# A new order of calls in a two-layer gated cross-attention kernel, with idle matmuls placed elsewhere

### Which function is being tuned?

```python
x = x + tanh(g_xattn[0]) * xattn0(layernorm(x), ctx)        # q, k, v, softmax, output product
x = x + tanh(g_ffn[0]) * bitlinear_ffn(layernorm(x))        # weights and activations rounded to few levels, gelu
x = x + tanh(g_xattn[1]) * xattn1(layernorm(x), ctx, ctx)   # the same with biases
x = x + tanh(g_ffn[1]) * mole_ffn(layernorm(x))             # dense product plus gated low-rank experts, relu

def xattn(query, kv, Wq, Wkv, Wc):
    q, k, v = heads(query @ Wq), heads(kv @ Wkv[:, :256]), heads(kv @ Wkv[:, 256:])
    probs = softmax((q * hd ** -0.5) @ k.T)
    return merge(probs @ v) @ Wc
```

### Which lines change?

All four lists of calls are reordered, and the tables of banks and turns with them; each call does what it did. ScalarE starts with `setup()` (a first use of Exp, and three small copies) and takes the eviction `xe(0, 0)` after it. Of the idle matmuls, the 17 at the start stay. The ten later ones are gone (one ahead of `s2(0, 0, 0)`, and 3, 2, 2 and 2 in the second layer's attention). Four new ones stand singly behind four of the first six projection calls of TensorE. The diff is cut here to ScalarE's and VectorE's first calls, TensorE's first calls, and the places of the idle matmuls.

```diff
+            setup()
             xe(0, 0)
-            setup()
             kh(0, 0)
+            qh(0, 0, 1)
+            qh(0, 0, 0)
             kh(0, 1)
-            qh(0, 0, 0)
-            qh(0, 0, 1)
+            qa(0, 0)
             ka(0, 0)
-            qa(0, 0)
             ka(0, 1)
+            ka(0, 2)
             xe(0, 1)
+            wa(0)
+            ve0(1)
+            qh(0, 1, 0)
+            qh(0, 1, 1)
+            wa(1)
             ka(0, 3)
-            qh(0, 1, 1)
...
             setup()
             stats(0, 0)
+            query_rows()
+            aggr(0, 0)
             stats(0, 1)
-            aggr(0, 0)
-            query_rows()
-            aggr(0, 1)
             norm(0, 0)
             unit_rows()
+            kl(0, 0)
+            aggr(0, 1)
+            ql(0, 0, 0)
             norm(0, 1)
-            kl(0, 0)
-            ql(0, 0, 0)
             ql(0, 0, 1)
+            kb(0, 1)
             kl(0, 1)
+            qb(0, 0)
             kb(0, 0)
-            qb(0, 0)
-            kb(0, 1)
-            kb(0, 3)
+            kb(0, 2)
             mx(0, 0, 0)
             mx(0, 0, 1)
-            ql(0, 1, 1)
-            ql(0, 1, 0)
             mx(0, 0, 2)
-            kb(0, 2)
             mx(0, 0, 3)
             mx(0, 0, 4)
+            ql(0, 1, 1)
+            pl(0, 0, 1)
+            ql(0, 1, 0)
...
             pe.wait_ge(idle_set, 1)
             keep_clock(17, 'XT', 0, 0)
             xt(0, 0)
-            k(0, 1, 0)
             k(0, 0, 0)
+            keep_clock(1, 'KSb', 0, 1)
             k(0, 0, 1)
-            k(0, 1, 1)
+            keep_clock(1, 'KSb', 0, 1)
             q(0, 0, 0)
             q(0, 0, 1)
-            ksel_(0, 0)
+            keep_clock(1, 'KSb', 0, 1)
+            k(0, 1, 0)
+            keep_clock(1, 'KSb', 0, 1)
+            k(0, 1, 1)
+            ksel_(0, 1)
             qsel_(0, 0, 0)
             qsel_(0, 0, 1)
-            ksel_(0, 1)
+            ksel_(0, 0)
+            ksel_(0, 2)
+            s1(0, 0, 0)
+            s1(0, 0, 1)
+            xt(0, 1)
+            v(0, 1, 0)
+            s1(0, 0, 2)
+            s1(0, 0, 3)
+            v(0, 1, 1)
+            q(0, 1, 1)
+            s1(0, 0, 4)
+            q(0, 1, 0)
+            mt(0, 0, 0)
+            s1(0, 0, 5)
+            mt(0, 0, 1)
             ksel_(0, 3)
-            s1(0, 0, 0)
-            xt(0, 1)
-            s1(0, 0, 1)
-            q(0, 1, 1)
-            q(0, 1, 0)
-            s1(0, 0, 2)
-            ksel_(0, 2)
-            s1(0, 0, 3)
-            v(0, 1, 0)
-            s1(0, 0, 4)
-            v(0, 1, 1)
             qsel_(0, 1, 0)
-            s1(0, 0, 5)
             qsel_(0, 1, 1)
-            mt(0, 0, 0)
             s1(0, 0, 6)
-            mt(0, 0, 1)
+            s2(0, 0, 0)
+            mt(0, 0, 2)
+            v(0, 0, 0)
             s1(0, 0, 7)
-            v(0, 0, 0)
-            keep_clock(1, 'S2', 0, 0, 0)
-            s2(0, 0, 0)
             s2(0, 0, 1)
             s1(0, 1, 0)
             v(0, 0, 1)
...
             s2(1, 0, 1)
             s1(1, 0, 4)
-            keep_clock(3, 'PV', 1, 0, 0)
             s2(1, 0, 2)
+            pv(1, 0, 0)
...
             qsel_(1, 1, 1)
             mt(1, 0, 3)
-            keep_clock(2, 'S1', 1, 1, 1)
+            s2(1, 0, 4)
             s1(1, 1, 0)
...
+            s1(1, 1, 1)
             s2(1, 0, 6)
-            keep_clock(2, 'MT', 1, 1, 0)
             s1(1, 1, 2)
+            pv(1, 0, 2)
...
-            pv(1, 0, 2)
             s1(1, 1, 4)
-            keep_clock(2, 'S2', 1, 1, 1)
+            s2(1, 1, 0)
+            pv(1, 0, 3)
```

More of the change, by code:

```diff
@@ L38 @@
 BANKS = {
-    ('XT', 0, 0): (6,), ('K', 0, 1): (3,), ('K', 0, 0): (0,), ('Q', 0, 0, 0): (5,), ('Q', 0, 0, 1): (4,),
-    ('KSa', 0, 0): (2,), ('KSb', 0, 0): (0,), ('QSa', 0, 0): (1,), ('QSb', 0, 0): (6,), ('KSa', 0, 1): (7,),
-    ('KSb', 0, 1): (2,), ('KSa', 0, 3): (4,), ('KSb', 0, 3): (5,), ('S1', 0, 0, 0): (0, 1), ('XT', 0, 1): (6,),
[16 rows of a table removed]
-    ('KSa', 1, 3): (1,), ('KSb', 1, 3): (7,), ('Q', 1, 0, 0): (5,), ('Q', 1, 0, 1): (4,), ('KSa', 1, 1): (2,),
-    ('KSb', 1, 1): (3,), ('QSa', 1, 0): (0,), ('QSb', 1, 0): (1,), ('V1', 0): (7,), ('S1', 1, 0, 0): (2, 3),
[17 rows of a table removed]
+    ('XT', 0, 0): (7,), ('K', 0, 0): (3,), ('Q', 0, 0, 0): (4,), ('Q', 0, 0, 1): (6,), ('K', 0, 1): (5,),
+    ('KSa', 0, 1): (7,), ('KSb', 0, 1): (1,), ('QSa', 0, 0): (2,), ('QSb', 0, 0): (3,), ('KSa', 0, 0): (0,),
+    ('KSb', 0, 0): (4,), ('KSa', 0, 2): (6,), ('KSb', 0, 2): (5,), ('S1', 0, 0, 0): (2, 3), ('S1', 0, 0, 1): (0, 1),
+    ('XT', 0, 1): (4,), ('V0', 1): (7,), ('S1', 0, 0, 2): (4, 5), ('S1', 0, 0, 3): (2, 3), ('Q', 0, 1, 1): (6,),
+    ('S1', 0, 0, 4): (0, 1), ('Q', 0, 1, 0): (4,), ('MT', 0, 0, 0): (7,), ('S1', 0, 0, 5): (2, 3), ('MT', 0, 0, 1): (5,),
+    ('KSa', 0, 3): (0,), ('KSb', 0, 3): (6,), ('QSa', 0, 1): (5,), ('QSb', 0, 1): (4,), ('S1', 0, 0, 6): (2, 3),
[12 rows of a table added]
+    ('KSa', 1, 0): (3,), ('KSb', 1, 0): (1,), ('KSa', 1, 3): (7,), ('KSb', 1, 3): (2,), ('V1', 1): (5,), ('XQ', 1): (7,),
+    ('XT', 2, 0): (4,), ('UP', 1, 0): (1,), ('Q', 1, 0, 1): (4,), ('Q', 1, 0, 0): (7,), ('UP', 1, 1): (3,),
+    ('KSa', 1, 2): (0,), ('KSb', 1, 2): (2,), ('QSa', 1, 0): (1,), ('QSb', 1, 0): (7,), ('V1', 0): (4,),
[17 rows of a table added]
 }
@@ L81 @@
         "pv": ((0, 0, 0), (0, 0, 2), (0, 1, 0), (0, 1, 2), (1, 0, 0), (1, 0, 2), (1, 1, 0), (1, 1, 2),),
-        "stats": ((0, 0), (0, 1), (1, 0), (2, 0), (1, 1), (2, 1), (3, 0), (3, 1),),
-        "aggr": ((0, 0), (0, 1), (1, 0), (2, 0), (1, 1), (2, 1), (3, 0), (3, 1),),
-        "norm": ((0, 0), (0, 1), (1, 0), (2, 0), (1, 1), (2, 1), (3, 0), (3, 1),),
+        "stats": ((0, 0), (0, 1), (1, 0), (1, 1), (2, 0), (2, 1), (3, 0), (3, 1),),
+        "aggr": ((0, 0), (0, 1), (1, 0), (1, 1), (2, 0), (2, 1), (3, 0), (3, 1),),
+        "norm": ((0, 0), (0, 1), (1, 0), (1, 1), (2, 0), (2, 1), (3, 0), (3, 1),),
         "kl": ((0, 0), (0, 1), (1, 0), (1, 1),),
[2 rows of a table removed]
[2 rows of a table added]
         "qb": ((0, 0), (0, 1), (1, 0), (1, 1),),
@@ L95 @@
         "wsc": ((),),
-        "rc": ((0, 0, 0), (0, 0, 1), (0, 1, 0), (0, 1, 1), (1, 0, 0), (1, 0, 1), (1, 1, 0), (1, 1, 1),),
-        "nr": ((0, 0, 0), (0, 0, 1), (0, 1, 0), (0, 1, 1), (1, 0, 0), (1, 0, 1), (1, 1, 0), (1, 1, 1),),
+        "rc": ((0, 0, 1), (0, 0, 0), (0, 1, 0), (0, 1, 1), (1, 0, 0), (1, 0, 1), (1, 1, 0), (1, 1, 1),),
+        "nr": ((0, 0, 1), (0, 0, 0), (0, 1, 0), (0, 1, 1), (1, 0, 0), (1, 0, 1), (1, 1, 0), (1, 1, 1),),
         "res": ((0, 0), (0, 1), (1, 0), (1, 1),),
[1 row of a table removed]
         "am": ((0,), (1,),),
@@ L136 @@
         "re": ((0, 0), (0, 1), (1, 0), (1, 1),),
-        "rstd": ((0, 0), (0, 1), (1, 0), (2, 0), (1, 1), (2, 1), (3, 0), (3, 1),),
-        "wq": ((0, 0, 0), (1, 0, 0), (1, 0, 1), (0, 0, 1), (0, 1, 0), (1, 1, 0), (0, 1, 1), (1, 1, 1),),
-        "xb": ((0,), (1,),),
+        "rstd": ((0, 0), (0, 1), (1, 0), (1, 1), (2, 0), (2, 1), (3, 0), (3, 1),),
+        "wq": ((0, 0, 0), (1, 0, 0), (0, 0, 1), (1, 0, 1), (0, 1, 0), (1, 1, 0), (0, 1, 1), (1, 1, 1),),
+        "xb": ((1,), (0,),),
         "brr": ((),),
@@ L356, in _ @@
             rstd(0, 1)
-            bo()
             wq(0, 0, 0)
             wq(1, 0, 0)
+            wq(0, 0, 1)
             wq(1, 0, 1)
-            wq(0, 0, 1)
             wq(0, 1, 0)
             wq(1, 1, 0)
+            bo()
             wq(0, 1, 1)
+            rstd(1, 0)
             wq(1, 1, 1)
-            rstd(1, 0)
+            rstd(1, 1)
             rstd(2, 0)
-            rstd(1, 1)
+            xb(1)
             rstd(2, 1)
             xb(0)
+            rstd(3, 0)
             brr()
-            xb(1)
-            rstd(3, 0)
             rstd(3, 1)
@@ L516, in re @@
                 A.activation(hid[:, t, h * 512:(h + 1) * 512], PS[:, bank("H", t, h), :], ACT.Relu).then_inc(done["re"], 1)
+            setup()
             xe(0, 0)
-            setup()
             kh(0, 0)
+            qh(0, 0, 1)
+            qh(0, 0, 0)
             kh(0, 1)
-            qh(0, 0, 0)
-            qh(0, 0, 1)
+            qa(0, 0)
             ka(0, 0)
-            qa(0, 0)
             ka(0, 1)
+            ka(0, 2)
             xe(0, 1)
-            ka(0, 3)
-            qh(0, 1, 1)
[L530 to L534, removed]
+            wa(0)
[3 more added lines that the diff above has]
+            wa(1)
+            ka(0, 3)
             qa(0, 1)
+            ex(0, 0, 0)
             wa(2)
-            wa(3)
-            ex(0, 0, 0)
-            tgt()
             ex(0, 0, 1)
@@ L542, in _ @@
             ex(0, 0, 2)
+            wa(3)
             ex(0, 0, 3)
             ex(0, 0, 4)
+            tgt()
             ex(0, 0, 5)
@@ L548, in _ @@
             ex(0, 0, 7)
+            ex(0, 1, 0)
             ue(0, 0, 1)
+            ex(0, 1, 1)
+            ex(0, 1, 2)
             ae(0, 0, 0)
             ae(0, 0, 1)
[L552 to L555, removed]
```

(380 more changed lines are left out.)

### What did one profiled run look like?

One profiled execution on the slowest core, in us unless ns is written; L12 is line 12 of the kernel. 1 busy time (PEld: TensorE's weight loads), 2 busy tenths in 40 slices (PEclk: granted clock), 3 DMA queues, 4 the chain that ended last, 5 costly groups with the idle time before them and its releaser, 6 DMA issues.

```text
span 147.9 us, 4040 instructions; the slowest of 8 cores (134.4 to 147.9 us)
## 1 busy us (share of the span) xinstructions
PE 141.6 (96%) x1291; PEld 101.3 (68%) x1291; DVE 90.1 (61%) x196; ACT 75.1 (51%) x128; POOL 23.7 (16%) x33
## 2 busy tenths in 40 slices
PE   4999999999999999999999998999999999999992
PEld 1348566778765856756747676766777789888981
DVE  4618998982675868578899877638663515122031
ACT  0076575858527798835396536253657631211310
POOL 7400000101992000011000098100000100100000
PEclk9998888888888888888888888668888888888888
DMA  2989599300008800000000000000000000000011
GB/s 77 244 196 236 151 340 310 78 4 0 4 0 286 283 2 4 0 2 4 0 0 2 4 0 0 7 0 2 4 0 4 0 4 0 0 4 0 0 35 35
DMA packets 6130, 8.61 MB, mean 58 GB/s; under 512 B 1792, under 2 KB 4224, under 8 KB 5856
## 3 DMA queue, kind: packets, MB, share of 16 engines
q1 hardware_dynamic: 5536, 7.74, 17.9%
q10 hardware_dynamic: 576, 0.62, 1.5%
HBM read 8.10 MB, written 0.26 MB: 57 GB/s over the span
## 4 chain that ended last, share of the span: by engine, by line
PE 95%; issue 2%; ACT 1%; DVE 1%; ACTq 0%; DVEq 0%
PE PS L1168 13%; PE PS L1151 13%; PE PS L1133 9%; PE PS L1086 6%; PE PS L1298 6%; PE PS L1277 6%; PE PS L1048 6%; PE PS L1056 5%; PE PS L1071 4%; PE PS L1120 3%; PE PS L1104 3%; PE PS L1195 3%; PE PS L1142 3%; PE PS L1259 2%; PE PS L1180 2%; PE PS L1242 2%
## 5 line engine op out<-in xcount | busy, mean ns | idle before, releaser
L719 DVE TENSOR_REDUCE mneg<-PS 128x2 f32<-128x1024 f32 x32 | 38.5, 1222 | 9.5 <-PE PS L1133 9.2
L456 ACT ACTIVATE prob<-PS 128x1024 f32<-128x1024 f32 x32 | 31.8, 1022 | 16.7 <-PE PS L1151 16.7
L1151 PEld LDWEIGHTS PS<-QS,KS 64*128 64x128 f32 x256 | 19.7, 221 | 6.6 <-issue 6.2
L1151 PE MATMUL PS<-QS,KS 64*128 64x128 f32 x256 | 21.9, 307 | 0.0
L1168 PE MATMUL PS<-prob,VS 128*32 128x128 f32 x512 | 20.8, 314 | 0.2 <-issue 0.2
L1168 PEld LDWEIGHTS PS<-prob,VS 128*32 128x32 f32 x512 | 15.7, 124 | 3.3 <-issue 2.8
L1133 PE MATMUL PS<-KS,QS 64*128 64x512 f32 x64 | 17.2, 537 | 0.6 <-ACT xqT L480 0.3
L327 POOL TENSOR_TENSOR rs<-rs,mhalf 128x1 f32<-128x1 f32 x8 | 4.8, 594 | 72.8 <-DVE rs L668 72.8
L1133 PEld LDWEIGHTS PS<-KS,QS 64*128 64x128 f32 x64 | 7.1, 211 | 6.8 <-issue 6.0
L1048 PE MATMUL PS<-idle 128*128 128x512 bf16 x27 | 9.3, 486 | 1.9 <-DVE idle L633 1.9
L727 DVE TENSOR_TENSOR QS<-PS,QS 128x256 fp32r<-128x256 f32 x16 | 6.7, 421 | 6.0 <-PE PS L1142 6.0
(11 more groups left out here) (129 smaller groups left out, 199.1 us busy)
## 6 DMA issues: line engine op xcount, KB each, us to landing
w1f<-ffn_w SPq DMA_DIRECT2D x2, 1024.0 KB, 8.9
w2f<-ffn_w SPq DMA_DIRECT2D x2, 1024.0 KB, 12.3
ctxT_s<-ctxT SPq DMA_DIRECT2D x2, 256.0 KB, 5.9
wv_s<-wv SPq DMA_DIRECT2D x2, 256.0 KB, 13.7
wo_s<-wo SPq DMA_DIRECT2D x2, 256.0 KB, 11.4
BRf<-ranks_out SPq DMA_DIRECT2D x1, 480.0 KB, 11.4
X<-x SPq DMA_DIRECT2D x1, 256.0 KB, 3.5
wk_s<-wk ACTq DMA_DIRECT2D x1, 256.0 KB, 5.3
```

The costliest lines, as they stand in the source:

```text
L456: A.activation(prob[:, n % 4, :, :, :].rearrange("p e k t -> p (e k t)"), PS[:, b:b + 2, :].rearrange("p e c -> p (e c)"), ACT.Exp, scale= ...
L719: V.tensor_reduce(mneg[:, t, u // 2, r:r + 65:64], PS[:, b:b + 2, :], AX.X, ALU.max, negate=True).then_inc(done["mx"], 1)
L1151: last = mm(PS[:, bank("S2", L, t, u) + e, tile * P:(tile + 1) * P], KS[L][rows, u, tile * P:(tile + 1) * P], QS[rows, t, u, :], start=Tru ...
```

### What were the times without the change?

| what | value |
|---|---|
| time, median of 3 runs | 150.67 us (150.44 to 150.75) |
| the profiled execution: its own time | 149.49 us |
| its span on the slowest core (core 5) | 147.9 us |
| spans of cores 0 to 7 | 134.4, 135.2, 134.4, 135.5, 147.7, 147.9, 135.6, 135.4 us |
| mean granted TensorE clock of cores 4 and 5, and of the others | 0.829 and 0.821, and 1.000 |
| TensorE busy, share of the span | 141.6 us, 96% |
| VectorE busy, ScalarE busy, GpSimd busy | 90.1 us (61%), 75.1 us (51%), 23.7 us (16%) |
| share of the chain that ended last: TensorE, issue, ScalarE, VectorE | 95%, 2%, 1%, 1% |
| idle matmuls of the kernel before | 27, 5.9% of the chain |

### What did the forecast say?

The prediction took TensorE to bound the kernel, with 95% of the chain: 150.7 - 3.0 + 0.9 = 148.6 us, plus 0.3 us for short gaps, forecast 148.9 us, range 146.6 to 151.8 us.

### Faster or slower?

Faster: a run takes 8.0% less time than it did.

The changed kernel took 138.89 us (median of 4 executions, 137.94 to 140.28), the kernel before 150.63 us (median of 4, 150.44 to 150.75): a ratio of 0.920, 95% interval 0.908 to 0.933.

What follows compares the result with a forecast made beforehand.

Steps and rivals of the forecast that it cites:

- The granted clock is 0.81 on this core: Slowest core, from 14 us on: TensorE holds 95% of the chain, so removed TensorE instructions shorten the end almost one for one.
- Without ten idle matmuls the time falls by 3.0 us: Nine in the second layer's attention give 2.68 us, one before the first layer's exponentials about 0.3 us.
- the loss that the prediction named as its rival: Second layer: clock falls from 0.81 to 0.50, about 1.4 us each, three times more, giving 153.1 us; slower: chance 0.30.
- the 0.3 us that it added for short gaps: Allowance for new short gaps, no place given: 0.3 us added to the sum of 148.6 us.
- Four new idle matmuls cost 0.9 us: Between the first projection products: about half of a 0.43 us f32 pass each, 0.9 us for four, with no wait hiding them.
- ScalarE's set-up first gains nothing: Start: the 1.28 us table load leaves the first transpose, queries come earlier, but TensorE was busy with key products; nothing counted.
- The reordering is worth half a microsecond at most either way: All call lists: reordering keeps all other TensorE work, so no more than half a microsecond faster or slower.

### Why was the prediction wrong?

**The main cause of the measured gain.** In the kernel before, a pair of cores was cut to a granted clock of 0.81 some 12.6 us into the program and held there to the end; in the changed kernel that did not happen. Over four comparisons 31 of 40 of the kernel before had it, at 149.5 to 153.1 us (four of them judged by their time alone, the cores of the others are on record), and none of ten of the changed one. On one chip it was eleven of eleven against none of six. On full-clock cores (mean granted clock 0.996 or more) the changed kernel takes 136.0 us and the kernel before 135.3 us. The gain is the clock, not a shorter schedule. Executions of the kernel before that were free of the lasting fall, nine on another chip, even have a median of 137.15 us, below the 139.4 us of the changed kernel's ten.

**The granted clock is 0.81 on this core, so instructions taken out of TensorE's stream shorten the end almost one for one.** This is the step that failed. The prediction took the 0.81 as given and forecast 148.9 us, 1.2% less. The profile had already shown six other cores with the same program at 134.4 to 135.6 us, so that about 12.5 us hung on the clock of two cores, and the step to 0.81, which the prediction put at 14 us, lay at 12.6 us, inside the stretch that the change reorders. The prediction priced the clock only as a risk of loss (a fall to 0.50, 153.1 us), never as something that the change could lift. The Trainium skill, "TensorE: Matmul & The Clock Gate", section "Seeing it yourself", tells of a peak-current limiter that takes a whole die to 13/16 of the clock, 0.8125, once three of its cores run dense matmuls. The level agrees with this case's 0.81. Its reach does not: in the profiled execution only one pair of cores was cut, with the two others of the same die at 1.000 (cores 4 and 5 at 0.83 and 0.82, cores 6 and 7 at 1.000), and the measurement decides.

**Without ten idle matmuls the time falls by 3.0 us.** Wrong in the old order. With only those ten taken out the kernel took 152.9 us against 151.0 beside it, because TensorE's clock then fell to 0.50 for stretches of the second layer, on 28 cores in six executions against none in seven, not counting those held at 0.81. The term was also too large: between held cores with the same mean clock, the ten cost 1.2 to 1.4 us. In the new order their absence does less harm, yet single cores still lose 1 to 2 us so: in the profiled execution of the changed kernel core 1 had the clock halved from 90.8 to 94.2 us and ended at 137.9 us, while full-clock cores ended near 136. These short falls are the loss that the prediction named as its rival, priced at three more on the slowest core; the 0.3 us that it added for short gaps is less than one of them costs.

**Four new idle matmuls cost 0.9 us.** Right in size for the chain: 0.22 us each, 0.88 us. Taking them out of the changed kernel gave back 0.45 us on full-clock cores, half of that. What the prediction missed is their other side: put alone into the kernel before, one behind each of the first four key products, they left none of four executions with a core held at 0.81, 139.8 us against 151.0 with seven of seven held, though full-clock cores then took 1.5 us more.

**ScalarE's set-up first gains nothing.** Right for the schedule, 135.55 against 135.45 us on full-clock cores. But moved alone it left three of five executions free of the 0.81, at about 138 us, where the kernel before beside it had none of seven free. That is few executions.

**The reordering is worth half a microsecond at most either way.** Right for the schedule again: with the order alone and the ten idle matmuls out, full-clock cores took 135.4 us against 135.3. Whether the order acts on the clock too is open: one of six executions was held against eight of seventeen, which can be chance.

**What was shown and what was only argued.** That the lasting fall decides the time, and that the changed kernel has it more rarely on the same chip, is shown. That no single part of the change is needed for it is shown as well: with the four idle matmuls taken out one of four executions was held, and with the four alone in the old order none of four, against seven of seven of the kernel before on that chip. The set-up's place alone left two of five held, and four more idle matmuls ahead of everything one of twelve against eight of seventeen; both point the same way on fewer or less distant counts. For the new order alone it is not shown. That the common factor is the later start of the first spreading products (12.7 us in the kernel before, 13.8 in the changed one) is argued from a correlation with one trace for most kernels, and on two of the six held cores traced the clock fell before the core's own spreading products began (12.8 against 12.97 us, 12.7 against 13.20 us). Why the change averts the fall stays open.

### What carries over to other kernels?

Look first at the spans and granted clocks of all cores: where the slowest core differs from its neighbours by its clock alone, its profile describes the lowered clock (TensorE with 95% of the chain, where a core at full clock has 75%), and the gain to be had is the distance to the neighbours, here 12.5 us, not some microseconds of schedule. Find the microsecond at which the clock steps down and ask what the change does there. Judge such a kernel by many executions on one chip and by its full-clock cores as well, since small edits that cost half a microsecond of schedule can decide some 9% of the time, and idle matmuls that look like waste may be holding the clock up: here, without the ten later ones, the old order took 152.9 us instead of 151.0.

### What did the runs show of the hardware?

- The granted clock went to 0.81 on both cores of a pair (0 and 1, 2 and 3, 4 and 5, 6 and 7) in every execution whose cores are on record, never on one alone. One to three pairs were held in one execution, which pair changed from execution to execution, and in the traces it lasted to the end of the program.
- In the kernel before the two cores of the pair stepped down at nearly the same time (12.8 and 12.6 us, each from its own first instruction), although the cores' first spreading products started 0.8 us apart (12.97 and 12.18 us).
- The same kernel on one chip was held in eight of seventeen executions, on two others in all of seven and all of eleven.
- A core held at 0.81 needs 146.8 to 151.5 us in the kernel before instead of 135.3 us, 8 to 12% more for a clock that is 19% lower. In one execution TensorE was busy for 141.6 us of 147.9 on a held core and for 125.6 us of 135.2 on a full-clock one: its work took 16.0 us longer, 13%, and 3.3 us of its idle time went.
- Without the ten idle matmuls in the old order, core 1 ran at a mean clock of 0.59 over 15 us though TensorE was busy for 14.25 of them.
